# Dummy matmuls of 512 columns: slots 4 to 15 in place of slots 4 to 39

## What was changed

The range of slots that have a 512-column dummy matmul into f_bank1 ends with slot 15 in place of slot 39: 12 such matmuls are left of 36. Nothing reads what they write.

```diff
 WARM_UP = 24
-FILLED = range(4, 40)
+FILLED = range(4, 16)
 LAST_SPLIT = 352
```

## The program it belongs to

```python
w = jnp.einsum('bhnd,bhmd->bhnm', qh, kh) * scale      # qh from _layernorm(x), kh = vh from ctx
w = w * mask + NEG * (1.0 - mask)                      # mask: |n - m| <= 128
a = jnp.einsum('bhnm,bhmd->bhnd', jax.nn.softmax(w, axis=-1), vh)
...
h = jax.nn.relu(jnp.einsum('bsd,hd->bsh', x, w1) + b1)
out = jnp.einsum('bsh,dh->bsd', float_quantize(h, 4, 3), float_quantize(w2, 4, 3)) + bq
...
x = x + jnp.tanh(g_xattn[0]) * _L0_xattn_ref(_layernorm(x, axis=-1), ctx_1024, ctx_1024)
x = x + jnp.tanh(g_ffn[0]) * _L0_ffn_ref(_layernorm(x, axis=-1), L0_ffn_w1, ...)
```

## Baseline

| | us |
|---|---|
| median of 3 runs | 242.32 (241.9 to 261.51) |
| profiled execution, its own time | 242.55 |
| its span (slowest core, core 4) | 240.8 |
| spans of the eight cores | 238.4 to 240.8 |
| TensorE matmuls busy | 227.5 (94%) |
| VectorE, ScalarE, GpSimd busy | 148.3, 156.8, 89.5 |

### Profiler output for the unedited kernel

How to read it: one execution, slowest core, us unless ns; L and a number is a source line. 1 busy time by engine, 2 the same in 40 slices (tenths; PEclk the granted TensorE clock), 3 DMA queues, 4 the chain that set the end, 5 groups by cost and what they waited for, 6 DMA issues and landing times.

```text
span 240.8 us, 6764 instructions; the slowest of 8 cores (238.4 to 240.8 us)
## 1 busy us (share of the span) xinstructions
PE 227.5 (94%) x2592; PEld 168.6 (70%) x2592; DVE 148.3 (62%) x463; ACT 156.8 (65%) x428; POOL 89.5 (37%) x143
## 2 busy tenths in 40 slices
PE   6948999999979999999999999999999999999995
PEld 6815445655648888787558888875788886588863
DVE  2495867779767658686998695569756502800004
ACT  3483887568778777987777889888678632033310
POOL 6321578567757855592512222223222110000000
PEclk9995999999997999999999999999999999999999
DMA  6685576733754662246014200000110000110002
GB/s 131 137 196 182 143 188 194 193 118 122 208 150 131 200 200 90 87 119 189 4 44 110 68 4 3 0 3 0 46 48 0 4 0 3 44 44 3 0 3 87
DMA packets 12336, 21.03 MB, mean 87 GB/s; under 512 B 2256, under 2 KB 2512, under 8 KB 12304
## 3 DMA queue, kind: packets, MB, share of 16 engines
q1 hardware_dynamic: 12304, 20.60, 30.6%
HBM read 13.38 MB, written 2.10 MB: 64 GB/s over the span
## 4 chain that ended last, share of the span: by engine, by line
PE 83%; DVE 6%; ACT 5%; issue 3%; POOL 1%; POOLq 0%; DVEq 0%; ACTq 0%
PE f_bank L918 33%; PE o_bank L965 9%; PE f_bank L937 9%; PE t_bank L1021 9%; PE s_bank L1063 6%; PE f_bank L989 3%; PE m_bank L873 3%; PE m_bank L897 3%; PE f_bank L1029 2%; PE f_bank L982 2%; ACT probs_t L598 1%; DVE masked L771 1%; PE t_bank L982 1%; PE s_bank L1048 1%; DVE stats L814 1%
## 5 line engine op out<-in xcount | busy, mean ns | idle before, releaser
L771 DVE CUSTOM_DVE_ANT_0 masked<-s_bank,mask 128x256 f32<-128x256 f32 (+1 forms) x128 | 61.8, 488 | 25.4 <-PE s_bank L1063 23.1
L598 ACT ACTIVATE probs_t<-t_bank 128x256 f32<-128x256 f32 (+1 forms) x128 | 55.0, 435 | 9.1 <-PE t_bank L1021 8.6
L488 POOL TENSOR_SCALAR_AFFINE_SELECT probs_t<-probs_t 128x512 f32<-128x512 f32 x48 | 31.0, 662 | 64.5 <-ACT probs_t L598 64.2
L568 ACT ACTIVATE hq<-f_bank,b_sb 128x256 fp8e4<-128x256 f32 x64 | 30.3, 474 | 36.9 <-PE f_bank L918 36.8
L609 ACT ACTIVATE masked<-masked,nbias 128x256 f32<-128x256 f32 (+1 forms) x80 | 44.2, 553 | 0.2 <-DVE nbias L771 0.2
L1063 PE MATMUL s_bank<-keys,queries 96*128 96x256 f16 (+1 forms) x128 | 39.4, 308 | 4.0 <-DVE nmax L771 2.0
L1021 PE MATMUL t_bank<-queries,keys 128*128 128x128 f16 x320 | 39.9, 224 | 2.5 <-ACT queries L602 1.6
L918 PE MATMUL f_bank<-xt_hi,w_hi 128*128 128x256 f16 x256 | 38.4, 272 | 0.1
L918 PE MATMUL f_bank<-xt_lo,w_hi 128*128 128x256 f16 x256 | 38.4, 272 | 0.0
L918 PE MATMUL f_bank<-xt_hi,w_lo 128*128 128x256 f16 x256 | 38.4, 272 | 0.0
L1021 PEld LDWEIGHTS t_bank<-queries,keys 128*128 128x128 f16 x320 | 24.0, 99 | 18.5 <-issue 7.3
(11 more groups left out here) (111 smaller groups left out, 302.0 us busy)
## 6 DMA issues: line engine op xcount, KB each, us to landing
w_raw<-in_L_ffn_w SPq DMA_DIRECT2D x16, 256.0 KB, 3.3
y<-in_L_ffn_w SPq DMA_DIRECT2D x16, 256.0 KB, 2.9
x<-in_x SPq DMA_DIRECT2D x8, 256.0 KB, 4.3
ctx_sb<-in_ctx SPq DMA_DIRECT2D x8, 256.0 KB, 4.6
queries<-packed_q SPq DMA_DIRECT2D x14, 128.0 KB, 2.5
out_y<-y SPq DMA_DIRECT2D x7, 256.0 KB, 2.0
keys<-packed_k SPq DMA_DIRECT2D x12, 128.0 KB, 2.6
queries<-packed_q SPq DMA_DIRECT2D x14, 64.0 KB, 2.3
```

Source lines behind the costliest of these rows:

```text
L488: nc.gpsimd.affine_select(out=corner, in_=corner, compare_op=ALU.is_ge, fill=0.0, base=0, pattern=[[0, GRP], [-1 if before else 1, P]], ch ...
L568: nc.scalar.activation(hq[:, f, s % 2, :], f_bank[(f + 1) % 2][:, 0:HALF * P], ACT.Relu, bias=b1_sb[:, f:f + 1], saturate=False).then_inc( ...
L598: nc.scalar.activation(probs_t[:, u % PROBS, h % GRP, 0:width * P], tile[:, 0:width * P], ACT.Exp, scale=SCALE).then_inc(expt_done, 1)
L771: nc.vector.tensor_tensor_reduce(masked[:, m % 3, 0:width * P], tile[:, 0:width * P], mask[:, col:col + width * P], scale, BIG, ALU.add, A ...
```

## Forecast, written ahead of the run

TensorE was taken to pace slots 16 to 39: at most 5.0 us of dummies leave, less 1.5 us of waits, so 242.3 - 3.5 = 238.8 us, put slightly higher at 239.1; range 236.8 to 243.0 us in 8 of 10 cases.

## Measured

New time over old: 0.9924, so faster.

| | before | after |
|---|---|---|
| median of 20 runs each, us | 242.43 | 240.60 |
| ratio, 95% interval | | 0.9924 [0.9903, 0.9945] |
| profiled execution: time, span of the slowest core | 242.55, 240.8 | 240.75, 239.0 |
| spans of the eight cores | 238.4 to 240.8 | 237.0 to 239.0 |
| matmuls busy on the profiled core | 227.5 | 222.6 |

The account below looks back on a forecast made before the run.

Parts of the forecast that it names:

- The price of a dummy: In slots 16 to 39, each of 24 dummies costs TensorE 0.21 us start to start, so at most 5.0 us leave.
- The waits that take their place: In slots 16 to 39, VectorE's longer operations make TensorE wait now and then, an estimated 1.5 us, leaving 3.5 us.
- VectorE with almost no slack as the cause: In slots 16 to 39, VectorE has 22.10 us of work against about 22.5 us for TensorE, so almost no slack.
- The comparison with slots 40 to 53: Slots 40 on have no dummies, yet TensorE is busy 9.49 of 9.50 us with VectorE at 7.31; backs 3.5 us.
- The gain reaching the end: Behind the stretch, waits shift earlier as a whole, then TensorE is always busy, so 3.5 us remain: 238.8 us.
- The clock as the risk to the gain: In slots 16 to 39 without dummies, TensorE should stay busy nine tenths of the time, so no long dip expected.
- The case for a slower kernel at 248 us: Real work fails to hold the clock: two 6 us dips cost some 3 us each; over 2% slower: 0.07.

## Afterwards

### Why the prediction came out: the price of a dummy right, the waits too small

The forecast was 239.1 us, a gain of 3.3 us; measured were 240.60 us and a gain of 1.8. That lies inside the range of 236.8 to 243.0 us, but so does the kernel before, with 242.43 us; the range says little for the mechanism.

**The price of a dummy (0.21 us, 5.0 us in all): right.** On core 0, 16 of the 23 distances from one score matmul to the next that had held a dummy fell by 0.20 to 0.22 us. A duration of 0.38 us in the record would have given 9 us; matmul records overlap, and only the distance between starts is a price. The Trainium skill has in "TensorE: Matmul & The Clock Gate", section "Wait — 56ns, not 53.3ns?", 215.7 ns from start to start for matmuls of 512 columns at full clock. The trace agrees, with 0.21 us.

**The waits that take their place (1.5 us): the step that was mis-sized.** They cost 2.65 us. From slot 16 to slot 40 the core needed 27.29 us before and 24.83 us after, a gain of 2.46 us for 5.1 us of matmuls removed. Of the rest 0.21 us is the dummy of slot 16, ahead of this stretch and of a wait for a transfer; 2.44 us went into waits in the stretch. This is the main cause of the small result: without the dummies TensorE does not run at its own pace in this stretch, but has to wait for VectorE or ScalarE in seven of 24 slots. It was shown in three ways. With the dummies put back in those seven slots alone, each right ahead of its wait, the stretch took 24.90 us in place of 24.83, so nearly all of 1.5 us of matmuls was free there. With VectorE's mask-and-maximum cut to 128 columns, it took 24.08 us. With, beside that, ScalarE's query copy no longer waiting for VectorE's norm, it took 23.23 us.

**VectorE with almost no slack as the cause: only part of it.** The prediction set 22.10 us of VectorE's work against a stretch of some 22.5 us. The 22.10 was read on core 0 in a window laid by the slots of core 4, which runs 1.6 to 2 us behind; in core 0's own slots 16 to 39 it is 20.9 us. TensorE waits for its row maxima in four slots, 1.5 us in sum, and for its copy of the outputs in one, 0.44 us. But taking 5 us off VectorE brought only 0.75 us, since other slots gave back what these won. The next 0.85 us came from order and not from load: ScalarE runs its program in order, its copy of the queries waits for VectorE's norm, and the exponential that frees TensorE's bank stands behind it. ScalarE is busy only 19.6 of 24.8 us in the stretch, and still 0.85 us hung on this one place. With both changes the stretch is 0.8 us above 27.29 - 4.9 = 22.4 us, what it would be without any added wait. The trace names 0.6 us of waits for ScalarE's queries and 0.3 us for VectorE's copy of out_t; that these are the rest fits the sum but is not shown, as neither was taken away.

**The comparison with slots 40 to 53, which run without dummies and with TensorE fully busy in slots 40 to 47: a weak argument.** Slots 40 to 47 took 9.59 us before and 9.60 us after, with VectorE at 7.4 us. Slots 24 to 31 fell from 10.09 to only 9.29 us, with VectorE at 7.5 us. That is 0.8 us for 1.7 us of dummies, at nearly equal sums of VectorE's work. That the order of the long operations makes the difference is likely, but was not tried.

**The gain reaching the end: nearly.** Cores whose clock was full all the way spanned 238.8 us before and 236.35 us after, though in different batches: some 2.4 us, the gain of the stretch. The median of the runs fell by 1.8 us. In the profiled run the stretch fell by 2.05 us in the mean of the eight cores, from 27.36 to 25.31 us, because five cores are held up at its start: three wait 0.4 to 0.7 us for an exponential in slot 17, a fourth 0.3 us longer in that slot, and one has its clock at half from 29.7 us. The distance between 2.05 and 1.8 us is within the interval.

**The clock as the risk to the gain: it didn't come.** Dips behind 66 us were on two cores of eight before and five after, which looked like a cost of the change. Over all cores of the runs compared, the mean granted clock was 0.988 before (27 runs) and 0.988 after (18 runs). With dummies added in slots 48 to 53 these dips went from all eight cores and the time stayed (ratio to the kernel before 0.9920, against 0.9924 without them). The case for a slower kernel at 248 us, by long dips in the stretch, did not arise either; one core of eight had one dip of 3.4 us, at 29.7 us, and was 1.3 us late by it.

### What to carry to other kernels

Price a removed instruction by the distance between starts, and then ask in each period of the schedule which engine is next in line: the gain ends where another engine's product is due, and busy shares of 73 to 83% (ScalarE before, VectorE after) do not show it. In an engine that runs in order, look at the instructions that wait in front of the one that others need; here moving one such wait out of the way brought 0.85 us, where 5 us less of work on the busier engine had brought 0.75. A filler matmul ahead of a wait that is as long is free; where no wait follows, it costs its full 0.21 us.

### What the runs showed of the hardware

- From slot to slot the schedule mostly repeats to 0.01 us across cores and kernels when the clock is full: slots 24 to 31 took 9.29 us on all eight cores after, and again on seven of eight with seven dummies back and on six of eight with dummies in slots 48 to 53 (9.33 to 9.38 us on the others). So a stretch tells differences of 0.1 us where the kernel's time, with an interval of half a per cent, does not.
- The clock fell to half (1.2 GHz) for 3.4, 6.8 or once 10.2 us, between 14 and 25 us in most cores, with the same program up to there: the kernel before lost none there on four of eight cores, the kernel after on one. TensorE was busy 2.1 to 2.3 of 4.0 us at 12 to 16 us on the four cores of before that kept the clock and 1.6 to 1.7 us on the four that lost it, but after, two cores with 2.2 us lost it as well; what decides it the runs don't tell.
- It can also fall between slots 16 and 39. In the run with the freed query copy, two cores fell to 1.2 GHz at 44.8 us; TensorE had been busy 3.03 of 4.80 us ahead of it on core 5, against 4.51 us on core 2, which kept 2.4 GHz. Both cores had first waited, 1.7 and 1.8 us, for the transfer of the keys, while core 5's DMA engines were busy to 0.96 (0.74 on core 2). The wait and the half clock cost these cores some 2 us each. Whether the faster schedule or chance made the transfer late is open.
- "Busy" understates waits: TensorE's idle time grew by 1.7 us in the stretch while 2.44 us were lost there. A score matmul of 384 columns reads 0.33 us though the next can start 0.17 us behind it, so the tail of its record covers the head of a wait. The Trainium skill says in "Perfetto Trace Analysis", section "Identifying the Most-Contended Engine", that matmul busy time is not a good measure of how close a kernel is to its limit, because pipelined instructions look smaller in the trace. The trace agrees on the measure, with 99% busy before in a stretch from which 9% could be taken; of the reason it shows the other side, records longer (0.33 us) than the distance to the next (0.17 us).
